# A gated recurrent layer in 32 tiles: the last tile finished by quarters, and three pieces of the start moved

### What does this kernel compute?

```python
xn = layernorm(x)                                        # x: 16 x 2048 x 2048, f32
# recurrent branch: rank 8 scan, skip, rank 32 ReLU branch
xn1 = layernorm(xn)*gamma + beta
h   = scan(xn1 @ W_in + b_in, sigmoid(decay_logit))      # h[t] = a*h[t-1] + u[t]
x1  = xn + h @ W_out + b_out + xn1 * D_skip
s   = x1 + relu((layernorm(x1)*gamma + beta) @ W_down + b_down) @ W_up + b_up
# gate: 8 bit fake quantisation of rows of xn, columns of kernel (2048 x 2048), bias
y   = relu(fake_quant(xn) @ fake_quant(kernel) + fake_quant(bias))
g   = silu(fake_quant(y, 8, -1))                         # the scale needs the maximum of a whole row
out = x + s * g
```

### What was edited?

The last tile no longer goes through `s_gate`, `v_gated`, `g_add` and `store`: `last` does quantisation, silu, product, addition (on VectorE instead of GpSimd) and store for one quarter after the other. In the start, the first half of tile 0's third quarter, `p_half(0, 2, 0)`, goes behind the turning of `z1` (step 16), `k_rows(3)` behind that of `k14` (step 17), and `s_rows(3)` behind step 18. `s_bias(1, 0)`, tile 1's first bias row, goes ahead of `p_skip(0)` and `s_square(0)`.

```diff
+        def last(c):
+
+            st, _ = cell(c)
+            s, t0 = place(c)
+            for q in range(4):
+                f = slice(512 * q, 512 * (q + 1))
+                S.put(lambda e, f=f: e.activation(q8[:, f], t1[:, f], AF.Relu, bias=0.0, scale=st[:, 13:14]), f"ym{c}")
+                S.put(lambda e, f=f: e.activation(g_t[:, f], q8[:, f], AF.Silu, bias=0.0, scale=st[:, 14:15]), f"add{c - 1}",
+                      prev=True, mark=f"g{c}_{q}")
+                V.put(lambda e, f=f: e.tensor_tensor(g_t[:, f], px[:, f], g_t[:, f], OP.mult), f"p5_{c}", f"g{c}_{q}")
+                V.put(lambda e, f=f: e.tensor_tensor(x_t[c % 4][:, f], x_t[c % 4][:, f], g_t[:, f], OP.add), f"xc{c}", prev=True,
+                      mark=f"add{c}_{q}")
+                Y.dma(lambda e, f=f: e.dma_start(out=dout[s, t0:t0 + CH, f], in_=x_t[c % 4][:, f]), d_o[c % 4], f"add{c}_{q}")
...
         p_wg()
         s_quant_x(1)
-        p_half(0, 2, 0)
-        k_rows(3)
         step(16)
         v_wg()
         g_piece("diag0")
+        p_half(0, 2, 0)
+        step(17)
+        k_rows(3)
         p_half(0, 2, 1)
-        step(17)
         g_piece("diag4")
         g_piece("diag8")
+        step(18)
         s_rows(3)
-        step(18)
         g_piece("diag12")
         g_piece("fills")
         step(19)
...
         s_seed(0)
+        s_bias(1, 0)
         p_skip(0)
...
         s_square(0)
-        s_bias(1, 0)
         s_center(2)
...
-            s_gate(i - 1)
             if m:
+                s_gate(i - 1)
                 p_half(i, 0, 0)
...
+            if not m:
+                last(i - 1)
+                continue
             v_gated(i - 1)
             g_add(i - 1)
...
-                    sync.wait_ge(d_o[s], 16 * len(range(s, NCH, 4)))
+                    sync.wait_ge(d_o[s], Y.dma_count[d_o[s]])
```

### What did one profiled run look like?

How to read it: one execution, slowest core, us unless ns; L and a number is a source line. 1 busy time by engine, 2 the same in 40 slices (tenths; PEclk the granted TensorE clock), 3 DMA queues, 4 the chain that set the end, 5 groups by cost and what they waited for, 6 DMA issues and landing times.

```text
span 633.9 us, 10516 instructions; the slowest of 8 cores (629.9 to 633.9 us)
## 1 busy us (share of the span) xinstructions
PE 570.5 (90%) x3818; PEld 292.8 (46%) x3818; DVE 518.6 (82%) x1144; ACT 526.2 (83%) x492; POOL 399.4 (63%) x652
## 2 busy tenths in 40 slices
PE   0467577999999999999999999999999999999990
PEld 0454453444444544444444444444444444444440
DVE  2999726888888888998888888888888888888742
ACT  2858858888888889888988899888888888888762
POOL 2568653666666666666666666666666666666533
PEclk9759779999999999999999999999999999999996
DMA  8998611666766667776766776767776666766511
GB/s 244 338 314 266 217 66 34 179 194 193 189 176 173 194 200 199 200 191 162 195 181 191 190 190 198 199 200 200 185 198 195 192 168 171 218 187 186 134 67 66
DMA packets 137093, 117.87 MB, mean 186 GB/s; under 512 B 126160, under 2 KB 126160, under 8 KB 126800
## 3 DMA queue, kind: packets, MB, share of 16 engines
q1 hardware_dynamic: 137040, 117.19, 65.1%
HBM read 52.17 MB, written 33.55 MB: 135 GB/s over the span
## 4 chain that ended last, share of the span: by engine, by line
PE 81%; DVE 7%; DMA 5%; POOL 3%; ACT 2%; issue 1%; SPq 0%; POOLq 0%; DVEq 0%
PE py L501 68%; PE px L545 4%; PE pu L537 3%; PE px L613 3%; DMA g<-L_ffn_kernelT 3%; DVE kst L319 2%; DMA x<-L_ffn_kernelT 2%; PE px L575 1%; DVE st L465 1%; POOL k L333 1%; PE pu L572 1%; PE pt L604 1%; POOL x L626 1%; DVE kq L370 1%; PE pt L559 1%
## 5 line engine op out<-in xcount | busy, mean ns | idle before, releaser
L501 PE MATMUL py<-kq,ixT 128*128 128x512 bf16 x2048 | 461.7, 380 | 3.6 <-ACT py L486 3.6
L501 PEld LDWEIGHTS py<-kq,ixT 128*128 128x128 bf16 x2048 | 194.7, 98 | 229.9 <-ACT py L486 12.5
L626 POOL TENSOR_TENSOR x<-x,g 128x512 f32<-128x512 f32 x128 | 172.5, 1378 | 105.5 <-DVE g L620 105.5
L486 ACT ACTIVATE py<-brow,st 128x512 f32<-128x512 f32 x128 | 87.9, 687 | 55.3 <-DVE st L509 54.9
L509 DVE CUSTOM_DVE_ANT_0 t<-py,sc_bc,st 128x512 f32<-128x512 f32 x96 | 70.9, 739 | 49.7 <-PE py L501 46.4
L620 DVE TENSOR_TENSOR g<-px,g 128x512 f32<-128x512 f32 x128 | 79.4, 683 | 5.0 <-ACT g L524 3.8
L428 DVE BATCH_NORM_STATS2 t<-x 128x6 f32<-128x512 f32 x128 | 81.2, 675 | 2.8 <-DMA x<-L_attn_x 2.8
L530 ACT ACTIVATE px<-xc,ln 128x512 f32<-128x512 f32 x128 | 80.3, 672 | 0.0
L465 DVE TENSOR_REDUCE st<-xc 128x1 f32<-128x2048 f32 x32 | 72.8, 2276 | 2.7 <-ACT xc L459 2.7
L474 ACT ACTIVATE zix<-xc,c,st 128x2048 f16<-128x2048 f32 x32 | 66.6, 2080 | 2.3 <-DVE st L467 2.3
L450 POOL TENSOR_SCALAR zix<-xc,ln 128x2048 bf16<-128x2048 f32 x32 | 65.6, 2049 | 3.8 <-POOL ln L446 0.3
(11 more groups left out here) (151 smaller groups left out, 571.9 us busy)
## 6 DMA issues: line engine op xcount, KB each, us to landing
x<-L_attn_x SPq DMA_DIRECT2D x32, 1024.0 KB, 5.1
out<-x SPq DMA_DIRECT2D x32, 1024.0 KB, 4.8
x<-L_ffn_kernelT SPq DMA_DIRECT2D x7, 1024.0 KB, 16.0
g<-L_ffn_kernelT SPq DMA_DIRECT2D x3, 1024.0 KB, 16.2
t<-L_ffn_kernelT SPq DMA_DIRECT2D x2, 1024.0 KB, 15.9
xc<-L_ffn_kernelT SPq DMA_DIRECT2D x2, 1024.0 KB, 16.7
spare<-L_ffn_kernelT SPq DMA_DIRECT2D x2, 1024.0 KB, 16.3
cst<-c_small SPq DMA_DIRECT2D x1, 512.0 KB, 10.8
```

Of the source, the lines that this page charges most:

```text
L486: S.put(lambda e: e.activation(py[q % 2][:], brow[:, 512 * q:512 * (q + 1)], AF.Identity, bias=0.0, scale=st[:, 5:6]), f"inv0_{c}", f"brow ...
L501: P.put(lambda e, j=j: e.matmul(bank[:], ixT[c % 2][:, 128 * j:128 * (j + 1)], kq[:, D * j + 512 * q:D * j + 512 * (q + 1)], start=False, ...
L626: G.put(lambda e, q=q: e.tensor_tensor(x_t[c % 4][:, 512 * q:512 * (q + 1)], x_t[c % 4][:, 512 * q:512 * (q + 1)], g_t[:, 512 * q:512 * (q ...
```

### What were the times without the change?

| what | value |
|---|---|
| time, median of 3 runs | 635.29 us (634.96 to 635.41) |
| the profiled execution | 635.44 us, span 633.9 us on the slowest core, 629.9 us on the fastest |
| busy share: PE, DVE, ACT, POOL | 90%, 82%, 83%, 63% |
| chain that ended last, by engine | PE 81%, DVE 7%, DMA 5%, POOL 3%, ACT 2% |
| granted TensorE clock, 80 to 90 us and 90 to 100 us | 0.66 and 1.00 |
| one bias row into a bank (L486, ACT, 128x512) | 687 ns |
| one product with `px` (L620, DVE, 128x512) | 683 ns |
| a 1024 KB store, issue to landing | 4.8 us |

### What was expected?

TensorE was taken to bound the kernel between start and end, with gains only at the edges. The terms 4.5 + 2.5 + 0.7 = 7.7 us gave 627.6 us, range 625.4 to 630.4 us.

### Faster or slower?

New time over old: 0.9917, so faster.

The kernel takes 629.84 us (median; 629.51 to 630.48) against 635.29 us before: by the ratio 0.9917 of before, interval 0.9897 to 0.9936, about 5.3 us less; the medians lie 5.45 us apart. The prediction was 627.6 us, so some two of the 7.7 us forecast did not come. The profiled execution took 630.48 us, its span is 628.9 us on the slowest core (core 7) and 623.3 us on the fastest. Medians and ratios leave disturbed executions out, and a time that is worked out from a ratio is the ratio times 635.35 us, the median of the kernel before beside the experiments.

A forecast was written before the change was run, and what follows sets the result against it.

The forecast's parts named there:

- The end: Last tile by quarters: ScalarE's eight pieces about 5.5 us, VectorE done at 626.6 us, store 2.8 us; 4.5 us less.
- Block 15 sooner: Start: z1 turned at about 78.2 us, block 15's first half out near 91 instead of 93.75 us; 2.5 us less.
- The early bias row: Start: tile 1's first product loses its 2.67 us wait, but tile 2's centring comes only 0.7 us sooner; 0.7 us counted.
- the three terms: Gains of 4.5 us at the end, 2.5 us for block 15 and 0.7 us for the bias row; sum 7.7 us.
- The strongest way to a slower time: Low clock through the new order, block 15 some 2 us later, small stores eat end's gain; about 637 us; slower 0.03.
- What moved nothing: Between start and end: TensorE bounds this untouched stretch; gains at the two edges shift everything behind and stay won.

### Why the prediction had the direction and the range, and missed the size

The change made the kernel 5.3 us faster, 0.9917 of before (0.9897 to 0.9936), 629.84 us; 7.7 us were forecast. Main cause: the last tile by quarters. With that alone the kernel took 0.9922 of before, 5.0 us less. The three pieces moved in the start won 2.0 us on the median core on the way to block 15 and gave nearly all of it back, because one of them, tile 1's early bias row, left TensorE idle for 3.22 us in one piece. On seven of eight cores the clock fell to half in that wait or just behind it; on five of them the eight products behind it, on the chain, took 3.62 us instead of 1.89 us.

**The end, forecast 4.5 us: right.** The sum was eight pieces of 687 ns on ScalarE, then a product and an addition of 683 ns on VectorE, then 2.8 us of store. The trace shows pieces of 0.72 us whose starts lie 0.70 us apart on average, VectorE done 7.04 us after the first of them (6.9 us forecast) and the store's end 2.3 us later. From the first quantisation of the last tile to the end of the span it is 9.4 us instead of 14.2 us, and the kernel with the end alone gained 5.0 us.

**Block 15 sooner, forecast 2.5 us: nearly the right size, by a path that lacked one wait.** The forecast was that TensorE turns `z1` at once, then does the half product, `k14` and the last rows, and that ScalarE then goes on to block 15. That TensorE had waited for those rows ahead of a `z1` that was ready is right: ScalarE had to wait for TensorE, and began to copy the turned `z1` out of PSUM 6.5 us after `z1` was ready. After the change it begins 5.1 us after, but what it then waits for is GpSimd: on all eight cores ScalarE stands for 2.9 to 3.6 us until GpSimd has made `wup`, which reads the buffer that this copy fills and comes behind `z1` in GpSimd's queue. From there it works without a stop up to the quantisation of block 15. So the way from `z1` to the turning of block 15 is 11.1 us on every core, though the half product ahead was slow, as supposed, and by different amounts (2.67 to 3.38 us). Before, the way took 12.5 to 13.8 us, the longest on the very core whose rows the forecast used, since there the half product was slowest (3.17 us, 1.89 to 2.70 us on the others): 2.7 us saved on that core, 2.0 us on the median core. What an earlier `wup` would add was not tried. With the bias row back in its old place, so that end and reordered steps were left, the kernel took 0.9894 of before, 1.8 us less than with the end alone; the intervals of those two ratios overlap, the 2.0 us of the stretch do not hang on them.

**The early bias row, forecast 0.7 us less: the step that failed, with the wrong sign.** The forecast was that tile 1's first product loses its wait of 2.67 us, and that the work which TensorE waits for next comes one bias row sooner. That much of the chain was right: the wait went, and the next turning, of tile 0's hidden row, came 0.4 us sooner against the turning of block 15 (15.09 instead of 15.47 us; the bias row left the chain with 0.58 us, but the instruction that writes the hidden row took 0.47 instead of 0.24 us, why is open). But the sum counted TensorE's waits as time only. Two waits, 2.67 us and 0.86 us, with 4.2 us of products between them, became one of 3.22 us. On the slowest core the granted clock averages 0.87 in that wait and 0.50 in the 5.5 us behind it. So the stretch from the turning of block 15 to the first run of 24 products of tile 1 grew from 23.61 to 25.50 us on five of eight cores. Moved alone, this row made the kernel 1.0 us slower (1.0015, 1.0005 to 1.0025). With the wait filled by 12 products that nothing reads, the clock stayed at 1.00 on all cores, the stretch fell to 23.2 us on six cores and 23.5 us on two, and the kernel took 627.67 us, 0.9879 of before. What the forecast left out is the clock behind the joined wait. By the ratios the three terms are then 4.96, 1.78 and 0.95 us, and that they add up to the 7.7 us forecast is in part luck: each ratio is uncertain by about 1 us, and the first and third terms are larger and the second is smaller than forecast.

The Trainium skill, "TensorE: Matmul & The Clock Gate", section "HAM oscillation — how this bites in real kernels", says that a long enough wait of TensorE between two groups of products puts its clock back, so that the next group starts slow. The trace agrees on five cores: 1.89 us before, 3.62 us behind the 3.22 us wait, and 1.89 us again when the wait is filled.

**The strongest way to a slower time** was, in the forecast, a low clock through all the reordered steps and four small stores in series, 637 us. On the slowest core the clock was low (0.52) from 78.5 to 83.4 us, but 1.00 from 83.4 to 88.0 us, and the small stores landed 2.0 us after their issue (median). The low clock that cost time came 20 us later, where the forecast did not look for it.

**What moved nothing.** From the run of 24 products to the last tile all takes 504.1 us before and after (504.57 us on core 7), so what is won or lost in the start arrives at the end in full. Only the slowest core counts: core 2 kept its clock in the same wait of 3.22 us, had 23.23 us in that stretch and ended at 623.3 us, 5.6 us ahead of core 7, part of which is that its `z1` was ready 3.0 us sooner.

### What carries over to other kernels?

A wait removed from a queue may come back as part of a longer one further on; for TensorE add up which waits will join, and price the products behind the joined wait at half clock when they lie on the chain. Before a piece of work is brought forward, look which wait the engine that uses it meets next: in the start ScalarE's next wait was for GpSimd, no longer for TensorE. Slack behind a slow group is worth something: eight products slowed to 3.50 us cost 0.5 us where a second wait followed (24.12 against 23.61 us for the stretch), and eight slowed to 3.53 us cost 1.65 us where none did (24.88 us with the early bias row alone, against 23.23 us with the clock kept). At the end of a kernel, where no engine is full, passing a tile by pieces through three engines and the store paid the whole of its sum.

### What had not been expected of the hardware

- The same wait has another outcome on another core of the same run. After 3.22 us the next eight products took 3.62 us on five cores, 2.63 and 2.71 us on two, 1.89 us on one. A wait of 2.67 us left the clock up on seven of eight cores in the kernel before and on all eight with the end alone changed; when the steps ahead of it had been reordered, the clock fell in it or just behind it on five of eight. What of the work ahead decides that was not tried. The Trainium skill, "TensorE: Matmul & The Clock Gate", section "Part 1: The HAM clock gate (the "warmup" mystery)", says that how many products run slow at first differs between executions of one kernel; here it differs between the cores of one execution.
- Products whose results nothing reads, 2.11 us of them, held the clock at 1.00 on all eight cores, and a wait of 1.27 us behind them did not lower it.
- A piece of 128x512 on ScalarE takes 0.72 us by itself against 2.00 us for 128x2048, so four of them cost 2.88 us; in a row their starts lie 0.70 us apart. The quarters cost ScalarE 1.6 us in all (5.59 us for eight against 4.03 us for two), and the chain still got shorter.
